# A four-stage MoE kernel: the sparse glu stage in f16 parts with plain scatters, and the shared expert turned round

## The edit

- The residual stays in `X`. The scatters of the sparse glu stage are plain ones into a new tensor with a row for each choice of each token (`y_d`); four may be in flight. Afterwards both rows of each token are read back and added.
- The sparse glu stage multiplies in three f16 parts; its weights are loaded, looked through and cut in the dense stage. Its normed rows are stored as f16 pairs and gathered as such, so four f16 transposes bring up both parts; its loops are unrolled.
- The routers use f16 rows and gate weights in three bf16 parts. Three of the four lots of the first sparse router run within the dense stage.
- The weights of the last stage (24 pieces) are staged and cut in the glu stage, the remaining 12 in the shared expert.
- The shared expert has its units in the partitions (32 steps for 4 lots), adds its bias in the activation and its answer to `X`; the last router runs inside its steps.

```diff
-        res_d = nc.dram_tensor("residual_rows", (TOKENS + P, C), F32, kind="Internal").ap()
+        y_d = nc.dram_tensor("answers_by_choice", (TOP1 * TOKENS + SLOT_TILES * P, C), F32, kind="Internal").ap()
...
@@ gpsimd: sparse glu stage, then the last one
-                pool.indirect_dma_start(out=res_d if i == 0 else out_d, out_offset=bass.IndirectOffsetOnAxis(ap=idx_out[:, b:b + 1], axis=0),
-                                        in_=ybuf[:, b, :], in_offset=None, compute_op=ALU.add).then_inc(added[i], 16)
+            for t in range(6):
+                fetch(0, t)
+            pool.wait_ge(dest_ok, 1)
+            for t in range(SLOT_TILES):
+                pool.wait_ge(g_y, t + 1)
+                pool.indirect_dma_start(out=y_d, out_offset=bass.IndirectOffsetOnAxis(ap=dest[:, t:t + 1], axis=0),
+                                        in_=glu_y[:, t % Y_RING], in_offset=None).then_inc(scattered[t % Y_RING], 16)
+                if t + 6 < SLOT_TILES:
+                    fetch(0, t + 6)
...
@@ tensor: within the dense steps
+                    if off in (6, 10, 14, 18):
+                        t = lot * LOT + (off - 6) // 4
+                        if t:
+                            pe.wait_ge(n_xT, TILES + t)
+                        rows_T(1, t, bank)
+                    if off in (7, 11, 15, 19):
+                        t = lot * LOT + (off - 7) // 4
+                        logits(1, t, ps[:, bank + 1, t % LOT * E1:(t % LOT + 1) * E1], x16T[:, t % 2], gw1_parts)
...
@@ tensor: sparse glu stage
+            def glu_up(t):
+                pe.wait_ge(g_xT, t + 1)
+                if t >= 2:
+                    pe.wait_ge(g_h, t - 1)
+                w = at(w13, expert(t))
+                for k in range(KC):
+                    ins = parts(ps[:, t % 2, :], x16T[:, t % 2, 0, k, :], x16T[:, t % 2, 1, k, :], w[:, 0, k, :], w[:, 1, k, :], k == 0, k == KC - 1)
+                ins.then_inc(g_up, 1)
...
+            for t in range(SLOT_TILES):
+                glu_up(t)
+                if t + 2 < SLOT_TILES:
+                    glu_T(t + 2)
+                if t >= 1:
+                    glu_units_T(t - 1)
+                if t >= 2:
+                    glu_down(t - 2)
...
@@ vector: sparse glu stage
+            for t in range(SLOT_TILES):
+                glu_mul(t)
+                if t >= 1:
+                    glu_units_lo(t - 1)
+                if t >= 3 and (t - 1) % 3 != 2 and early < EARLY:
+                    early_lo(early)
+                    early += 1
+                if t >= 2:
+                    glu_answers(t - 2)
...
@@ vector: shared expert
+            for m in range(SHARED_STEPS):
+                for q in late_pieces(m - 1):
+                    late_lo(q)
+                shared_lo(m)
+                if m == 0:
+                    norm_lot(1, 1, LN_EPS, normed_ok[1])
+                if m in (4, 5):
+                    y_add(2, m - 4)
...
+                if m == 24:
+                    find_slots(1)
+                if m == 25:
+                    learnings(1)
...
+                if m == 28:
+                    slot_lists(1)
...
@@ tensor: shared expert, 32 steps
+                units = slice(j * P, (j + 1) * P)
+                for k in range(KC):
+                    ins = parts(ps[:, m % 2, :], w1[:, 0, 0, k, units], w1[:, 0, 1, k, units], xnT2[:, g % 2, 0, k], xnT2[:, g % 2, 1, k], k == 0, k == KC - 1)
+                ins.then_inc(s_gate_ok, 1)
...
+                for t in range(LOT):
+                    out = ps[:, 4 + 2 * (g % 2) + t // 2, (t % 2) * C:(t % 2 + 1) * C]
+                    units_hi, units_lo = (units_T0[:, m % 2, v, t * P:(t + 1) * P] for v in range(2))
...
+                    nc.tensor.matmul(out, units_hi, w2[:, E1, 0, j, :], start=False, stop=False, skip_group_check=True)
+                    nc.tensor.matmul(out, units_hi, w2[:, E1, 1, j, :], start=False, stop=False, skip_group_check=True)
+                    ins = nc.tensor.matmul(out, units_lo, w2[:, E1, 0, j, :], start=False, stop=(j == HCD - 1), skip_group_check=True)
```

More of the change, by code:

```diff
@@ L61 @@
 HALVES = KC * FD // CHUNK
-LOOK = NE * KC * FD // UNITS0
-LOOK_RING = 3
-OLD_LOOK = NE * KC * FD // TILES
+BLOCK = KC * FD
+W13_PIECES = E1
+W2C_PIECES = E1 // 2
+GLU_PIECES = W13_PIECES + W2C_PIECES
+LOOKS = 2 * NE * BLOCK // CHUNK
+RAW_RING = 3
+EARLY, LATE = 12 * HALVES, 6 * HALVES
+FREE_P, FREE_Q = 0, 4
+STAGES = 4
+STAGED = EARLY - 2 * HALVES
+STAGED_LATE = LATE - 2 * HALVES
+SHARED_STEPS = LOTS * HCD
+Y_RING = 4
 TOKEN_SCALE = 2.0 ** 10
@@ L191, in token_mixers @@
         peak0 = flat_h[:, 192:194]
+        gw0, gw1, gw2 = (flat_h[:, o:o + KC * n].rearrange("p (k e) -> p k e", k=KC) for o, n in ((1024, E0), (1056, E1), (1072, E1)))
         peak0_T = flat_h[0:2, 256:256 + P]
@@ L369, in by_loop @@
[L369 to L375, removed]
+        dest_ok = sem("dest_ok")
+        r_done = [sem(f"r_done{i}") for i in range(2)]
+        g_in = [[sem(f"g_in{i}{b}") for b in range(4)] for i in range(2)]
+        g_T = sem("g_T"); g_xT = sem("g_xT"); g_up = sem("g_up"); g_act = sem("g_act"); g_h = sem("g_h"); g_hT = sem("g_hT")
+        g_high = sem("g_high"); g_low = sem("g_low"); g_down = sem("g_down"); g_y = sem("g_y")
@@ new lines, in token_mixers, with row_tile @@
+        scattered = [sem(f"scattered{b}") for b in range(Y_RING)]
+        added = sem("added")
+        y_in = [sem(f"y_in{g}") for g in range(LOTS)]
+        x3_ok = sem("x3_ok")
+        s_gate_ok = sem("s_gate_ok"); s_h = sem("s_h"); s_high = sem("s_high"); s_low = sem("s_low"); s_dn = sem("s_dn"); x4_ok = sem("x4_ok")
+        out_stored = sem("out_stored")
+        def row_tile(m):
+            for g, first in ((1, 1), (2, 7), (3, 14)):
+                if first <= m < first + LOT:
+                    return g * LOT + m - first
+            return None
@@ L377, in token_mixers, with late_pieces @@
+        def late_pieces(m):
+            if 12 <= m < 28 and m % 2 == 0:
+                return ((m - 12) // 2,)
+            if 28 <= m < 32:
+                return (STAGED_LATE + m - 28,)
+            return ()
         block = ctx.enter_context(nc.Block())
@@ new lines, in out_store @@
+            def out_store(g):
+                sp.wait_ge(x4_ok, 2 * (g + 1))
+                sp.dma_start(out_d[g * WIDE:(g + 1) * WIDE].rearrange("(t p) c -> p t c", p=P), X[:, g * LOT:(g + 1) * LOT, :]).then_inc(out_stored, 16)
+            for t in range(LOT):
+                rows_store(1, t)
+            for m in range(SHARED_STEPS):
+                t = row_tile(m - 1)
+                if t is not None:
+                    rows_store(1, t)
+                if m == 9:
+                    sp.wait_ge(x3_ok, 2 * LOTS)
+                for q in late_pieces(m + 2):
+                    if q < STAGED_LATE:
+                        late_load(q)
+                if m == 26:
+                    sp.wait_ge(learnt_ok[1], 1)
+                    late_load(STAGED_LATE)
+                    late_load(STAGED_LATE + 1)
+                if m % HCD == 3 and m > HCD:
+                    out_store(m // HCD - 1)
@@ L532, in _ @@
+            for q in range(STAGED_LATE + 2, LATE):
+                late_load(q)
+            out_store(LOTS - 1)
+            sp.wait_ge(added, 16 * SLOT_TILES)
+            sp.wait_ge(spare_rows, 32)
         @block.gpsimd
@@ new lines, in _ @@
+            act.wait_ge(r_done[0], 1)
+            for t in range(2):
+                glu_rows(t)
+            early = 0
+            for t in range(SLOT_TILES):
+                gelu_glu(t)
+                if t >= 1:
+                    glu_units_hi(t - 1)
+                if t + 2 < SLOT_TILES:
+                    glu_rows(t + 2)
+                if t >= 2 and t % 3 != 2 and early < EARLY:
+                    early_hi(early)
+                    early += 1
+            glu_units_hi(SLOT_TILES - 1)
@@ new lines, in _ @@
+            act.wait_ge(x3_ok, 2)
+            act.wait_ge(shared_bias_in, 16)
+            for t in range(LOT):
+                rows_hi(2, t)
+                if t:
+                    shared_home(t - 1)
+            shared_home(LOT - 1)
+            for m in range(SHARED_STEPS):
+                gelu_shared(m)
+                shared_hi(m)
+                t = row_tile(m - 1)
+                if t is not None:
+                    rows_hi(2, t)
+                t = row_tile(m - 2)
+                if t is not None:
+                    shared_home(t)
+                if m == 22:
+                    act.wait_ge(top_d[1], 1)
+                    nc.scalar.activation(ex1[:], ex1[:], ACT.Exp, scale=1 / TOKEN_SCALE).then_inc(top_e[1], 1)
+                for q in late_pieces(m):
+                    late_hi(q)
@@ L926, in _ @@
+            for t in range(SLOT_TILES):
+                gelu_wide(t)
+                if t:
+                    wide_hi(t - 1)
+            wide_hi(SLOT_TILES - 1)
         @block.vector
@@ L1236, in _, with find_slots @@
+            sums(LOTS - 1)
```

(264 more changed lines are left out.)

1378 lines of the change are left out of this document (621 added, 757 removed).

## The program it belongs to

```python
# dense glu stage: 16 experts of 192 units, the best 8 weighted
glu = silu(einsum('th,ehi->tei', x, w_gate)) * einsum('th,ehi->tei', x, w_up) * combine[:, :, None]
out = einsum('tei,eih->th', glu, w_down)

# sparse glu stage: 8 experts of 256 units, the best 2, weights divided by their sum
h = gelu(x @ w1[e].T, approximate=False) * (x @ w3[e].T)
out = out + combine[:, e:e + 1] * (h @ w2[e].T)

# last stage: a shared expert and 8 experts (best 2), 1024 units each, with biases
hs  = gelu(x @ Ws1.T + bs1);  acc = hs @ Ws2.T + bs2
h   = gelu(einsum('btd,efd->btef', x, W1) + b1)
y   = einsum('btef,edf->bted', h, W2) + b2
out = SCALE * (acc + einsum('bted,bte->btd', y, gates))
```

## The kernel as it stood

| what | value |
|---|---|
| median of three runs (range) | 1259.92 us (1259.79 to 1261.95) |
| the profiled execution: its time, its span | 1262.74 us, 1261.0 us |
| PE busy | 1043.7 us (83%) |
| VectorE (DVE) busy | 600.2 us (48%) |
| ScalarE (ACT) busy | 410.1 us (33%) |
| GpSimd (POOL) busy | 444.8 us (35%) |
| mean granted clock of TensorE | 0.918 |
| dense stage, first glu matmul, last glu scatter landed, first shared matmul | to about 547, 596.9, 825.4, 854.1 us |

### Profiler output for the unedited kernel

How to read it: one execution, slowest core, us unless ns; L and a number is a source line. 1 busy time by engine, 2 the same in 40 slices (tenths; PEclk the granted TensorE clock), 3 DMA queues, 4 the chain that set the end, 5 groups by cost and what they waited for, 6 DMA issues and landing times.

```text
span 1261.0 us, 20194 instructions
## 1 busy us (share of the span) xinstructions
PE 1043.7 (83%) x6385; PEld 654.6 (52%) x6386; DVE 600.2 (48%) x1130; ACT 410.1 (33%) x610; POOL 444.8 (35%) x485
## 2 busy tenths in 40 slices
PE   0698499899999999973766667548999999999996
PEld 0554256466666666641333233225677776767774
DVE  8846477754454455456334442247365333323231
ACT  0221466533333333330323331113265333333331
POOL 9400033333333333301456666411111244444432
PEclk9955699999999999985989999868899999999998
DMA  8300031135444444326763323241251122222221
GB/s 283 112 0 1 19 114 61 58 95 158 141 126 152 143 137 142 119 89 259 207 168 65 76 49 54 40 144 35 75 188 38 38 37 37 42 33 42 34 37 22
DMA packets 67833, 115.70 MB, mean 92 GB/s; under 512 B 9203, under 2 KB 40232, under 8 KB 67523
## 3 DMA queue, kind: packets, MB, share of 16 engines
q1 hardware_dynamic: 51747, 86.14, 22.6%
q0 software_dynamic: 15744, 22.56, 10.5%
q10 hardware_dynamic: 288, 6.29, 1.2%
HBM read 95.81 MB, written 19.14 MB: 91 GB/s over the span
## 4 chain that ended last, share of the span: by engine, by line
PE 61%; issue 11%; DMA 9%; DVE 8%; POOL 8%; ACT 2%; POOLq 1%; SPq 0%; DVEq 0%; ACTq 0%
PE ps L1487 13%; PE ps L1489 13%; PE ps L1488 13%; DMA residual_rows<-ybuf,idx_out 7%; PE ps L1482 5%; PE ps L1665 3%; PE ps L1667 3%; PE ps L1666 3%; POOL h L609 2%; POOL residual_rows L635 2%; PE ps L1721 2%; POOL xcur L618 2%; PE ps L1550 1%; DVE R L982 1%; PE ps L1581 1%
## 5 line engine op out<-in xcount | busy, mean ns | idle before, releaser
L609 POOL TENSOR_TENSOR h<-h,R 128x512 f32<-128x512 f32 x96 | 127.5, 1328 | 366.6 <-ACT h L785 257.3
L1487 PE MATMUL ps<-R 128*128 128x512 f16 (+1 forms) x448 | 156.9, 362 | 15.3 <-DVE R L1135 8.8
L1488 PE MATMUL ps<-R 128*128 128x512 f16 (+1 forms) x448 | 156.8, 361 | 0.0
L1489 PE MATMUL ps<-R 128*128 128x512 f16 (+1 forms) x448 | 156.7, 361 | 0.0
L862 ACT ACTIVATE h<-ps,unscale 128x1024 f32<-128x1024 f32 x55 | 61.4, 1117 | 233.9 <-PE ps L1489 233.9
L1159 DVE TENSOR_TENSOR h<-ps,h 128x512 f32<-128x512 f32 x96 | 66.1, 689 | 146.7 <-POOL h L609 146.7
L618 POOL DMA_INDIRECT xcur<-normed_rows,idx_in x94 | 94.7, 1007 | 100.3 <-POOL idx_in L614 71.5
L791 ACT ACTIVATE hT<-h 128x512 f16<-128x512 f32 x96 | 60.5, 630 | 195.6 <-DVE h L1159 186.0
L1487 PE MATMUL ps<-R,hT 128*128 (+1 forms) x440 | 119.9, 273 | 0.0
L1489 PE MATMUL ps<-R,hT 128*128 (+1 forms) x440 | 119.9, 272 | 0.0
L1488 PE MATMUL ps<-R,hT 128*128 (+1 forms) x440 | 119.8, 272 | 0.0
(11 more groups left out here) (264 smaller groups left out, 2034.6 us busy)
## 6 DMA issues: line engine op xcount, KB each, us to landing
R<-weights_by_expert SPq DMA_DIRECT2D x192, 128.0 KB, 3.0
spare<-in_w SPq DMA_DIRECT2D x48, 384.0 KB, 3.9
R<-in_w SPq DMA_DIRECT2D x30, 512.0 KB, 4.1
R<-in_wgu SPq DMA_DIRECT2D x32, 192.0 KB, 6.2
normed_rows<-R SPq DMA_DIRECT2D x8, 512.0 KB, 3.9
R<-in_w ACTq DMA_DIRECT2D x1, 4096.0 KB, 13.6
R<-in_wd SPq DMA_DIRECT2D x8, 384.0 KB, 6.3
spare<-in_w SPq DMA_DIRECT2D x6, 512.0 KB, 4.8
```

What stands on the lines that cost most here:

```text
L609: pool.tensor_tensor(s_gate[:, b], s_gate[:, b], combs[:, n % RING], ALU.mult).then_inc(m_comb, 1)
L1487: nc.tensor.matmul(out, a_hi, w_hi, start=start, stop=False)
L1488: nc.tensor.matmul(out, a_hi, w_lo, start=False, stop=False)
L1489: return nc.tensor.matmul(out, a_lo, w_hi, start=False, stop=stop)
```

## Expected

It took TensorE to bound the dense and last stages and chained accumulating scatters the glu stage. Sum: 1260 + 20 (dense) - 8 (router) - 90 (glu) - 6 (reload) + 4 (shared) = 1180 us, between 1145 and 1215.

## On the chip

Change in run time: +8.6%.

The changed kernel takes 1368.2 us (1363.89 to 1373.13, 4 runs) beside 1259.86 us of the kernel before: a ratio of 1.0857, with a 95% interval of 1.0818 to 1.0895. The profiled execution has a span of 1366.6 us and a mean granted clock of 0.89 where it was 0.918.

What follows compares the result with a forecast made beforehand.

Steps and rivals of the forecast that it cites:

- the last stage is PE bound again and hardly changes: Last sparse stage: bound by TensorE (PE), taking 39 times 6.8 us as before.
- The glu stage, -90 us forecast: Sparse glu stage: scatters no longer wait for each other; 3.4 us a tile, 139 us in all with the tail.
- The strongest way to be slower: Glu stage: GpSimd and software queue, not chaining, hold the tile at 5.4 us; about 1270 us; slower had chance 0.04.
- The dense stage, +20 us forecast: Dense stage: twelve router tiles enter the PE stream at 1.4 us each, with peak turns and a few stalls.
- The shared expert, +4 us forecast: Shared expert: steps, router tiles and list matmuls 107 us; with 25 us of stalls 132 where 128 was.
- Router before the glu stage and reload, -8 and -6 us forecast: Before glu, one lot, slot search and list matmul stay: 50 to about 42 us; reload to first shared matmul: 29 to 23.

## Looking back

### Why the prediction was wrong

The prediction was 1180 us, from 1260 and five terms; measured were 1368.2 us, slower than before by 108. The main cause is the last sparse stage, where GpSimd now issued each gather too late for TensorE.

- **The step that failed: "the last stage is PE bound again and hardly changes".** It grew from 277 to 402 us. The change also rewrote GpSimd's program there: the gather of tile t+4 is issued behind the wait for the answer of tile t and its scatter; before, it stood ahead of the scatter of tile t-1. Answer (0.50 us), scatter (1.59), gather to landing (2.78), transposes (0.39 and 0.88) and down matmuls form a ring of 9.61 us a tile, and of about 11.2 in the 14 turns whose mean granted clock was 0.85 (10.3 on the mean), where a tile of TensorE's work takes about 6.8. TensorE waited 87.4 us for gathered rows there; before, it had no such wait. With the gather moved ahead again in the last stage, and nothing else, the kernel took 1251.4 us, 117 less, and the stage 285. With the gather of the kernel before put back to the same place (behind the scatter of tile t, two scatters later than it was), that kernel took 1495.1 us instead of 1260. The arithmetic of the stage was rightly read as unchanged (TensorE is busy 271 us in it with the order mended, 264 before); the order in which an engine that is not busy issues its work was not followed.
- **The glu stage, -90 us forecast.** Measured were -63 (228 to 165 us), and -94 with the gather ahead there too (134 us). The size was right for the work, and about 31 us of it was lost to the same order. The reason given, that the scatters no longer wait for each other, was partly wrong: with the order mended and each plain scatter waiting for the one before, the stage still took 148 us, so four in flight are worth 14 us. The tile of 5.85 us was explained as 2.1 us of scatter on GpSimd "and then" 3.75 of landing, but the landing is counted from the scatter's start (817.00 us for both) and holds the 2.1. Landings were longer than that one, too: 4.6 us on the median and up to 6.9. In the chain of waits of the kernel before they have 72% of 640 to 680 us, but 17% of 680 to 720; there GpSimd's own program nearly fills the 5.5 us between two scatters (start us, us, engine, line, operation; idle before):

```profile
700.78 1.01 POOL L618 DMA_INDIRECT xcur<-normed_rows,idx_in  x1 [0.79 <-POOL idx_in L614]
...
702.89 2.45 POOL L635 DMA_INDIRECT residual_rows<-ybuf,idx_out  x1 [0.89 <-POOL idx_out L624]
704.78 0.76 POOL L614 COPY idx_in<-token 128x1 int32 x1
706.34 1.01 POOL L618 DMA_INDIRECT xcur<-normed_rows,idx_in  x1 [0.80 <-POOL idx_in L614]
```

  The change took the index copies out and made the scatter plain, and GpSimd's busy time in the stage fell from 135 to 73 us. What each of these two, the f16 parts and the f16 transposes gave, no run told apart.
- **The strongest way to be slower** was said to be GpSimd and the software queue holding the glu tile at 5.4 us, for 1270 us in all (two us more on each of 39 tiles would have made it 1258). The suspect engine was the right one, but not for being busy (26% of the span), and the stage was the wrong one.
- **The dense stage, +20 us forecast, +34 measured.** TensorE's busy time there grew by 15 us (374 to 389), as the router tiles were costed. The stall was mis-sized: idle time went from 8 to 27 us. TensorE's longest named waits there are these (line, released by: us in total, times, longest): for the f16 row parts of the router tiles, which VectorE writes, and for VectorE's product of a step.

```profile
PE ps L1735 <- DVE hT L1142: 11.1, 4, 4.0
PE ps L1611 <- DVE h L1200: 6.3, 6, 3.0
```

  For each of three lots VectorE runs 21 dependent instructions of 4 elements (the norm) ahead of the product that the next steps wait for; for the first lot they last from 279.88 to 284.59 us, and GpSimd, which multiplies once a step, stands idle for 5.4 us where 2.6 is the rule (GpSimd's pieces of the chain after: start us, length us, what). That this run of small instructions causes the waits is read from the trace and was not tested.

```profile
272.37 2.60 issue
...
279.55 1.53 POOL h L635
281.08 5.40 issue
```

- **The shared expert, +4 us forecast, +28 measured** (130 to 158). TensorE is busy 116 us in it and idle 42. Its longest named wait is below (engine, tile, line, released by: us in total, times, longest); it is for the f16 row pairs of the router tiles, which VectorE prepares between reloads, norms and slot search. Also read, not tested.

```profile
PE ps L1735 <- DVE ybuf L1142: 23.7, 12, 4.3
```

- **Router before the glu stage and reload, -8 and -6 us forecast, -10 and -9 measured.**

With the order mended in both stages the kernel takes 1220.8 us. The 41 us that then remain above the forecast (38 in the profiled execution) are the dense stage (417 us, 15 more than its window and term give), the shared expert (157, 23 more) and the last stage (286, 9 more), less about 9 us in the other three.

The size of the ring at full clock could have been put together from the trace before. The Trainium skill, "DMA: Bandwidth & Descriptors", section "Anatomy of one DMA — SWDGE (gpsimd) path", gives about 2.0 us plus bytes over 436 GB/s for a DMA issued from GpSimd, an estimate of 2.3 us for 128 rows of 1 KB; the trace has 2.78 us from the gather's issue to its landing, in the same range. The same section says that a semaphore wait "happens on the issuing sequencer before dispatch". By that rule a gather behind a waiting scatter can't start however idle the DMA engines are, and the trace agrees: the gather of each turn begins 0.30 us after the scatter's end, with the DMA engines 16% busy.

### What to carry to other kernels

A gather issued by an in-order engine is only as early as the wait in front of it: for every prefetch, note which tile's work it stands behind, and at which step of the consumer that tile is done and the fetched one is needed. When a loop is rewritten, compare this order even in stages whose arithmetic stays. One place in the order can decide: with the gather of tile t+4 behind the scatter of tile t the last stage took 402 us, with that of t+5 behind it 285. A last stage that kept TensorE busy for 264 of 277 us was no safer for that: a change that moves its prefetches can still stop it.

### What the runs showed of the hardware

- A wait of TensorE costs more than its own length. In the last stage the mean granted clock fell from 0.99 to 0.93 with waits of up to 3.2 us in 35 of 39 tiles; it was 1.00 in the turns of 9.6 us and 0.85 in those of about 11.2 (TensorE's busy time for the same instructions was 300 us, and 271 with the order mended), and to 0.77 in the kernel before with the gather behind the scatter and waits of up to 5.1 us; there TensorE's busy time for the same matmuls rose from 264 to 355 us. The Trainium skill, "TensorE: Matmul & The Clock Gate", section "HAM oscillation — how this bites in real kernels", describes a kernel that waits for DMAs and is pushed between 1.2 and 2.4 GHz; this case's ten transposes of a tile, 2.40 us at the lower level (granted clock 0.50) and 1.09 at the higher (1.00), agree.
- An indirect scatter of 128 rows of 1 KB occupied GpSimd for 0.99 us when plain, 1.59 us when accumulating in the last stage, and 2.38 us (median) when accumulating in the glu stage of the kernel before (1.56 us in its last tiles).
- The changed kernel and its variants spread more from run to run than the kernel before: with the gather ahead in the last stage 1242.23 to 1256.75 us, beside 1257.03 to 1263.6 of the kernel before. No cause was looked for.
